# Attention over pairs of heads, with its steps in tables

## The edit

- Heads go in four pairs (DUOS). The context product accumulates head 2m in partitions 0 to 63 and head 2m+1 in 64 to 127, 7 rounds of two products per pair, all 392 columns wide. VB holds both heads' value weights side by side, block by block, so that 4 output products of 130 columns serve two heads (8 of 65 before).
- What runs at each step is read from tables (TILE_STEPS, TURN_STEPS, CONTEXT_STEPS, COPY_STEPS, OUT_STEPS). Scores, turned maxima and three projections share a ring of three banks; tiles for maxima and output products share two slots of two banks.
- The exponentials PT have three buffers in place of two, the third in the space of h1.
- Heads 0 and 1 (BY_LANES) have their maxima turned tile by tile into two rows and copied by ScalarE directly to Qs; heads 2 to 7 take the transfer as before.
- Tiles made directly from the parts: 4 (head 0), not 6. Tokens are turned at step 3, not 6.
- The last pair's division and addition become eight fused operations of 64 columns, each followed by its statistics.
- Fillers: 4 after the first projections, 6 before head 1's tiles, 2 in the norm ahead of the first expert stage, 3 not 2 while it waits for its stacks, and 6 not 4 after the last output products.

Where functions were rewritten, only the new side stands here; blank lines are left out.

```diff
@@ -36,16 +36,27 @@
 HEADS, R = 8, 32
 KT = 7
 TK = TOK // KT
-ROUNDS = (KT + 1) // 2
-DIRECT = 6
+DUOS = HEADS // 2
+SLOTS = 3
+BOTH = 2 * (D + 1)
+DIRECT = 4
 POOL_KEYS = (0, 2, 4, 5)
-FIRST_HALVES = 8
-TURN_LATER, LAST_LATER = 1, 2
-KEYS_AFTER = (1, 6)
-TURN0_AFTER = (5, 0)
-TURN1_STEP = (0, 2)
+BY_LANES = 2
+FIRST_STEP = -4
+TILE_STEPS = (-4, -4, -4, -4, -3, -1, -1, 2, 4, 4, 6, 8, 9, 9, 11, 13,
+              15, 15, 17, 19, 21, 22, 25, 26, 27, 29, 31, 33, 38, 39, 41, 42)
+TURN_STEPS = (-2, 5, 10, 16, 22, 29, 35, 45)
+PROJECTION_STEPS = (-4, -4, -2)
+VALUE_STEP = 3
+CONTEXT_STEPS = ((8, 10, 13, 16, 20, 20, 25),
+                 (28, 28, 34, 34, 34, 36, 40),
+                 (44, 44, 44, 48, 48, 48, 48),
+                 (55, 56, 56, 56, 56, 56, 56))
+COPY_STEPS = (25, 40, 50, 56)
+OUT_STEPS = (46, 51, 53, 56)
 LOWEST = -44.0
-WARM_START, WARM_WEIGHTS, WARM_CONSTANTS, WARM_ROWS, WARM_STACKS = 11, 3, 2, 4, 2
+WARM_START, WARM_WEIGHTS, WARM_CONSTANTS, WARM_ROWS, WARM_STACKS = 11, 3, 2, 4, 3
+WARM_PARTS, WARM_KEYS, WARM_SUM = 4, 6, 6
 HG = 4
 E0, E1 = 4, 8
...
+        first_layers = sb("first_layers", [128, 2 * E0, HALF])
+        h1 = first_layers[:, :, :].rearrange("p (e h) n -> p e h n", h=2)
...
-        QZ = sb("QZ", [128, 2, 2, HALF], F32R)
+        QZ = sb("QZ", [128, 2, HALF], F32R)
-        VB = sb("VB", [128, HEADS, D + 1])
-        PT = sb("PT", [TK, 2, KT, HALF])
+        VB = sb("VB", [128, DUOS, BOTH])
+        PT = [*(sb(f"PT{n}", [TK, KT, HALF])[:, :, :] for n in range(2)), first_layers[0:TK, 0:KT, :]]
...
@@ -238,45 +250,34 @@
-        MAX_BANKS, SCORE_BANKS, OUT_BANK = (0, 2), (4, 5), 7
-        CTX_BANK = [6] * (HEADS - 2) + [3, 0]
+        MAX_SLOTS, SCORE_BANKS, CTX_BANK = ((0, 1), (2, 3)), (4, 5, 7), 6
...
+        QK_BANKS = (0, 1, 2)
+        STEPS = range(FIRST_STEP, HEADS * KT + 1)
+        def at_step(steps, s):
+            return [n for n, step in enumerate(steps) if step == s]
+        ORDER, SLOTTED = [], []
+        for s in STEPS:
+            if 0 <= s < HEADS * KT:
+                ORDER.append(("score", s))
+            ORDER += [("turn", n) for n in at_step(TURN_STEPS, s)] + [("project", n) for n in at_step(PROJECTION_STEPS, s)]
+            SLOTTED += [("tile", k) for k in at_step(TILE_STEPS, s)] + [("out", m) for m in at_step(OUT_STEPS, s)]
+        RING_AT = {item: i for i, item in enumerate(ORDER)}
+        SLOT_AT = {item: i for i, item in enumerate(SLOTTED)}
+        def ring_bank(kind, n):
+            return SCORE_BANKS[RING_AT[kind, n] % len(SCORE_BANKS)]
+        def slot(kind, n):
+            return MAX_SLOTS[SLOT_AT[kind, n] % 2]
+        X1_BANK, LOGIT1_BANK, OUTT_BANK, PAIR_BANKS, SPREAD_BANKS, SUM1_BANK, IDLE_BANK = 0, 1, 7, (2, 3, 4, 5), (0, 7, 2, 3), 6, 5
...
+            for m in range(DUOS - 1):
+                pool.wait_ge(max_done, SLOT_AT["out", m] + 1)
+                for h in range(2):
+                    if m == h == 0:
+                        pool.wait_ge(out_started, 1)
+                    else:
+                        pool.wait_ge(added, 2 * m + h)
+                    values = part[:, m % 2, :, :, :].rearrange("p b (t h) d -> p (b t) h d", h=2)[:, :, h, :]
+                    nc.gpsimd.tensor_tensor(OUT[:, :, :], OUT[:, :, :], values, ALU.add).then_inc(added, 1)
...
+            def projected(n):
+                scalar.wait_ge(ring_full, RING_AT["project", n] + 1)
+                nc.scalar.activation(parts(n, 1)[0], bank(ring_bank("project", n)), ACT.Copy).then_inc(qk_hi, 1)
+                nc.scalar.activation(whole[:, n, :], bank(ring_bank("project", n)), ACT.Copy).then_inc(ring_done, 1)
             def max_rows(n):
+                turned = P[:, ring_bank("turn", n), :]
+                scalar.wait_ge(ring_full, RING_AT["turn", n] + 1)
+                if n < BY_LANES:
+                    nc.scalar.activation(Qs[3 * R:3 * R + 2, n, :], turned[0:2, 0:HALF], ACT.Copy).then_inc(ring_done, 1)
+                else:
+                    if n >= BY_LANES + 2:
+                        scalar.wait_ge(max_in[n - 2], 16)
+                    nc.scalar.activation(mT[:, n % 2, :], turned[0:2 * NT, 0:T], ACT.Copy).then_inc(ring_done, 1)
+            def exponentials(s):
+                n, u = divmod(s, KT)
+                scalar.wait_ge(ring_full, RING_AT["score", s] + 1)
+                nc.scalar.activation(PT[n % SLOTS][:, u, :], P[0:TK, ring_bank("score", s), 0:HALF], ACT.Exp, scale=float(D) ** -0.5)\
+                  .then_inc(ring_done, 1)
+            def context_out(m):
+                scalar.wait_ge(av_done, m + 1)
+                if m >= 2:
+                    scalar.wait_ge(max_full, SLOT_AT["out", m - 2] + 1)
+                nc.scalar.activation(CT[:, m % 2, :], bank(CTX_BANK), ACT.Copy).then_inc(ctx_done, 1)
+            def values_in():
+                scalar.wait_ge(xv_full, 1)
+                scalar.wait_ge(cleared, 3)
+                nc.scalar.activation(XV[:, :, 0:D - 1], P[0:TK, XV_BANK, 0:KT * D].rearrange("p (j d) -> p j d", d=D)[:, :, 0:D - 1],
+                                     ACT.Copy).then_inc(xv_done, 1)
+            for s in STEPS:
+                if 0 <= s < HEADS * KT:
+                    exponentials(s)
+                for n in at_step(TURN_STEPS, s):
+                    max_rows(n)
+                for n in at_step(PROJECTION_STEPS, s):
+                    projected(n)
+                if s == VALUE_STEP:
+                    values_in()
+                for m in at_step(COPY_STEPS, s):
+                    context_out(m)
             scalar.wait_ge(outT_full, 1)
...
                     last = mm(P[h * D:(h + 1) * D, VO_BANK, 0:HEADS * D], A("fold", D), A("vo", D))
                 last.then_inc(vo_full, 1)
-            norm(MOE0, gate_sums, 0)
+            norm(MOE0, gate_sums, 2)
...
             norm(ATT, token_rows, 2)
             pe.wait_ge(normed, 2 * ATT + 2)
+            def projection(dst, n, g):
                 rows = slice(0, D) if n == 0 else slice((n - 1) * D, n * D)
                 weights = A("qw" if n == 0 else "kw").rearrange("p (g n) -> p g n", g=2)
+                return mm(dst, weights[rows, g, :], xhat[rows, :])
             for n in range(3):
+                projection(bank(QK_BANKS[n]), n, 0).then_inc(qk_full, 1)
+            busy(WARM_PARTS, CTX_BANK)
+            def ring_free(kind, n):
+                at = RING_AT[kind, n]
+                if at >= len(SCORE_BANKS):
+                    pe.wait_ge(ring_done, at - len(SCORE_BANKS) + 1)
+                elif SCORE_BANKS[at] == HT_BANK:
+                    pe.wait_ge(out_started, 1)
+            def slot_free(kind, n):
+                at = SLOT_AT[kind, n]
+                if at >= 2:
+                    pe.wait_ge(max_done, at - 2 + 1)
+            def stack_in(n):
+                pe.wait_ge(queries_in[n], 16 * 3)
+                pe.wait_ge(keys_in[n], 16 * 3)
+            def max_tile(k):
+                n, t = divmod(k, NT)
+                slot_free("tile", k)
+                if k == NT:
+                    busy(WARM_KEYS, CTX_BANK)
+                if n > 0 and t == 0:
+                    stack_in(n)
+                for c in range(2):
+                    dst = P[0:T, slot("tile", k)[c], 0:HALF]
+                    if k < 2:
+                        pe.wait_ge(qk_lo[0], min(2 * k + c + 1, 3))
+                    if k < DIRECT:
+                        pairs = ((0, KH), (0, KL), (1, KH))
+                        for i, (q, key) in enumerate(pairs):
+                            if k == 0:
+                                pe.wait_ge(apart, q + 1)
+                                pe.wait_ge(qk_hi if key is KH else qk_lo[0], c + 2)
+                            last = mm(dst, QZ[:, q, t * T:(t + 1) * T], key[:, 0, c * HALF:(c + 1) * HALF], i == 0, i == len(pairs) - 1)
+                    else:
+                        last = mm(dst, Qs[0:3 * R, n, t * T:(t + 1) * T], Ks[0:3 * R, n, c * HALF:(c + 1) * HALF])
+                last.then_inc(max_full, 1)
             def max_turn(n):
                 pe.wait_ge(mhl_ready, n + 1)
+                ring_free("turn", n)
+                turned = P[:, ring_bank("turn", n), :]
+                if n < BY_LANES:
+                    for t in range(NT):
+                        last = nc.tensor.transpose(turned[0:2, t * T:(t + 1) * T], mhl[:, n % 2, 2 * t:2 * t + 2].bitcast(F32), A("ident", T)[:, 0:T])
                 else:
+                    last = nc.tensor.transpose(turned[0:2 * NT, 0:T], mhl[:, n % 2, :].bitcast(F32), A("ident", T)[:, 0:T])
+                last.then_inc(ring_full, 1)
+            def project(n):
+                ring_free("project", n)
+                projection(bank(ring_bank("project", n)), n, 1).then_inc(ring_full, 1)
+            def score(s):
+                n, u = divmod(s, KT)
                 if u == 0:
+                    if n < BY_LANES:
+                        pe.wait_ge(ring_done, RING_AT["turn", n] + 1)
+                    else:
```

(191 more changed lines are left out.)

74 lines of the change are left out of this document (5 added, 69 removed).

## The program it belongs to

```python
q = jnp.einsum('btd,hrd->bhtr', x, Q)
k = jnp.einsum('bud,hrd->bhur', x, K)
scores = jnp.einsum('bhtr,bhur->bhtu', q, k) / sqrt(d)
attn = jax.nn.softmax(scores, axis=-1)
ctx = jnp.einsum('bhtu,bud->bhtd', attn, x)
out = jnp.einsum('bhtd,hde->bte', ctx, VO)
...
h = h + _L1_attn_ref(_layernorm(h, axis=-1), L1_attn_Q, L1_attn_K, L1_attn_VO)
```

## The kernel as it stood

| | us |
|---|---|
| time, median of 3 runs (range) | 137.93 (137.63 to 138.63) |
| profiled execution, its own time | 137.77 |
| its span on the slowest core | 135.9 |
| cores' spans | 134.3 to 135.9 |
| TensorE (PE) busy, fillers included | 124.8 (92%) |
| fillers within that | 19.7 |
| VectorE (DVE) busy | 75.1 (55%) |
| ScalarE (ACT) busy | 69.2 (51%) |
| GpSimd (POOL) busy | 29.1 (21%) |

### Its profile

How to read it: one execution, slowest core, us unless ns; L and a number is a source line. 1 busy time by engine, 2 the same in 40 slices (tenths; PEclk the granted TensorE clock), 3 DMA queues, 4 the chain that set the end, 5 groups by cost and what they waited for, 6 DMA issues and landing times.

```text
span 135.9 us, 2072 instructions; the slowest of 8 cores (134.3 to 135.9 us)
## 1 busy us (share of the span) xinstructions
PE 124.8 (92%) x679; PEld 66.6 (49%) x679; DVE 75.1 (55%) x201; ACT 69.2 (51%) x160; POOL 29.1 (21%) x41
## 2 busy tenths in 40 slices
PE   7989999878899998999899999999999999989960
PEld 2347625435554464675664546464545345446530
DVE  0284574926954345599955767585856010357460
ACT  3004797586795158505755645545555675027500
POOL 8940030605100010952800002020201020300300
PEclk9999999999999999999999999999999999999999
DMA  2999910000000000671651013140000000000002
GB/s 45 265 275 282 256 36 2 0 2 0 0 0 5 0 0 21 158 219 44 179 133 38 12 45 89 33 106 1 0 1 2 1 5 0 5 0 0 0 5 89
DMA packets 3979, 8.00 MB, mean 59 GB/s; under 512 B 1052, under 2 KB 2332, under 8 KB 3968
## 3 DMA queue, kind: packets, MB, share of 16 engines
q1 hardware_dynamic: 3440, 6.51, 18.2%
q0 software_dynamic: 384, 1.20, 3.4%
q10 hardware_dynamic: 144, 0.15, 0.4%
HBM read 3.92 MB, written 0.30 MB: 31 GB/s over the span
## 4 chain that ended last, share of the span: by engine, by line
PE 66%; DVE 11%; ACT 10%; DMA 6%; issue 2%; SPq 1%; DVEq 0%; ACTq 0%
PE P L586 64%; DMA XF<-xf 6%; ACT rs L415 2%; ACT rs L417 2%; DVE nmx L1236 1%; DVE xhat L1105 1%; ACT sq L425 1%; ACT L432 1%; DVE eb3r L1142 1%; DVE above L1176 1%; SPq L311 1%; ACT act L457 1%; DVE tokens L1062 1%; DVE gate_below L1171 1%; ACT tokens L445 0%
## 5 line engine op out<-in xcount | busy, mean ns | idle before, releaser
L1236 DVE TENSOR_REDUCE nmx<-P 98x1 f32<-98x784 f32 x32 | 30.9, 974 | 14.2 <-PE P L586 13.6
L556 ACT ACTIVATE PT<-P 112x392 f32<-112x392 f32 x56 | 25.7, 493 | 18.0 <-PE P L586 17.9
L586 PE MATMUL P<-PT,XV 112*64 112x392 f32 (+1 forms) x128 | 25.1, 475 | 0.0
L586 PE MATMUL P<-Qs,Ks 98*112 98x392 f32 x56 | 21.2, 396 | 0.0
L586 PE MATMUL P<-zeros 128*128 128x512 bf16 x63 | 19.7, 425 | 1.3 <-DVE zeros L1019 1.0
L586 PE MATMUL P<-Ks,Qs 96*98 96x392 f32 x52 | 17.0, 351 | 0.1
L586 PEld LDWEIGHTS P<-Qs,Ks 98*112 98x112 f32 x56 | 9.4, 175 | 14.4 <-ACT PT L556 12.6
L398 POOL TENSOR_TENSOR OUT<-OUT,part 98x256 f32<-98x256 f32 x7 | 5.1, 727 | 45.7 <-DVE part L1255 45.7
L586 PEld LDWEIGHTS P<-PT,XV 112*64 112x64 f32 x128 | 6.5, 135 | 8.5 <-issue 8.4
L586 PEld LDWEIGHTS P<-zeros 128*128 128x128 bf16 x63 | 5.8, 108 | 8.5 <-issue 3.6
L586 PEld LDWEIGHTS P<-Ks,Qs 96*98 96x98 f32 x52 | 8.3, 165 | 1.7 <-DVE nmx L1236 1.4
(11 more groups left out here) (209 smaller groups left out, 177.7 us busy)
## 6 DMA issues: line engine op xcount, KB each, us to landing
Qs<-QH SPq DMA_DIRECT2D x16, 49.0 KB, 1.9
Ks<-KH POOLq DMA_DIRECT2D x8, 98.0 KB, 2.8
Ks<-KH SPq DMA_DIRECT2D x8, 98.0 KB, 2.2
weights_moe<-table_moe SPq DMA_DIRECT2D x1, 640.5 KB, 11.3
XT<-xt SPq DMA_DIRECT2D x2, 294.0 KB
XF<-xf SPq DMA_DIRECT2D x2, 294.0 KB, 7.8
weights_att<-table_att SPq DMA_DIRECT2D x1, 544.5 KB, 12.6
weights_mid<-table_mid SPq DMA_DIRECT2D x1, 516.5 KB, 9.2
```

The lines of the kernel that those rows point to most:

```text
L556: nc.scalar.activation(PT[:, n % 2, u, :], P[0:TK, score_bank(k), 0:HALF], ACT.Exp, scale=float(D) ** -0.5).then_inc(exp_done, 1)
L586: return nc.tensor.matmul(dst, lhsT, rhs, start=start, stop=stop, **more)
L1236: nc.vector.tensor_reduce(nmx[:, n % 2, t:t + 1], P[0:T, b0:b0 + 2, 0:HALF], AX.XY, ALU.max, negate=True).then_inc(max_done, 1)
```

## Expected

TensorE was taken to bound the kernel from 65.9 to 118.7 us. Savings of 6.1 us less 2.8 us of added costs gave 3.3 us net, perhaps 0.3 more: 134.3 us predicted, range 132.6 to 136.6.

## Timing with the edit

The edit saved 3.7% of the run time.

The changed kernel took 133.01 us (median of 4 runs, 132.15 to 134.47) beside 137.78 us for the kernel before (median of 4 runs, 137.63 to 138.63). The ratio of the runs is 0.9626 with a 95% interval of 0.9578 to 0.9674, so it is faster by 3.7%, or about 5 us.

The account below looks back on a forecast made before the run.

Parts of the forecast that it names:

- TensorE sets the pace: Attention stage, 65.9 to 118.7 us: the chain of waits holds almost only TensorE, so work taken out of it counts.
- Output products: Attention stage: four products per pair of heads instead of four per head, about 1.0 us per pair, saving 3.4 us.
- Context products without the split last round: Attention stage: 3.5 full pairs at 3.0 us per head against 2.6 plus 0.6; 1.0 us saved for eight heads.
- Two tiles fewer made directly from the parts: Heads 0 and 1: eight products fewer net, at 0.21 us each, saving 1.7 us.
- Six fillers: Ahead of head 1's tiles: fillers at about 0.31 us each add 1.9 us.
- 0.6 us idle at the last seven scores: Last seven scores, ahead of the last context: paced by exponentials, leaving some 0.6 us idle as a cost.
- The tail: End of the kernel: eight fused updates replace two wide VectorE operations, costing 0.3 us.
- 0.3 us for rows of maxima without a transfer: Heads 0 and 1: rows made without a transfer give perhaps 0.3 us more gain.
- The opposite case: Hand-placed steps: TensorE waits 0.03 us at each of 56; with output products costing as before, 139.5 us; slower, chance 0.08.

## Afterwards

### Why the prediction was right, and where its terms were wrong

The direction and the size held: 134.3 us was forecast, with a range of 132.6 to 136.6, and 133.0 measured. The reading that TensorE sets the pace in this stage, so that the work taken out of it is the gain, was right. But the sum came out near the truth by luck: terms that were too high made up for one that was missed.

**The main cause** of the measured gain is that context products stand in fewer, longer groups, together with a third bank that lets scores run ahead meanwhile. A context product is a narrow float32 product (64 output rows). Each group of them costs 0.33 us beyond its own work, by the starts of products, and there are 13 groups up to the end of the context instead of 30. From the first score product to the last context product TensorE took 48.32 us instead of 55.63. The fewer groups are 5.3 to 5.6 us of these 7.3. With the rounds taken apart again (26 groups) the changed kernel took 137.95 us, all of the gain lost, of which 1.1 us was a new wait for a copy. With the groups kept but two banks instead of three in the ring that scores share, it took 137.79 us, also all of it lost, to waits for exponentials. In the kernel before, rounds placed by twos with two banks took 137.01 us: 4.6 us were due and 0.8 came. So neither part gives the gain alone, though the kernel before with both parts and nothing else was not run. The two losses can't be added: each part is worth some 4.8 us only while the other is there.

- **Output products, forecast at 3.4 us saved.** Right in kind, too high. They took 5.22 + 0.92 = 6.1 us on TensorE before and 2.47 + 1.11 = 3.6 after: 2.6 us saved. Split again in the changed kernel, they made it slower by 1.5 us. The forecast took the last 0.92 us for every head, which includes the lag to the result; within the attention stage their records start 0.087 us apart (eight records 0.70 us).
- **Context products without the split last round, forecast at 1.0 us.** 2.6 us were saved there, and 2.3 more in scores and maxima, but for another reason. A head's last round, half as long as the others, took 0.49 us where a full one took 0.81, and both hold 0.15 us that is paid once per group. What is left, 0.34, is half of the 0.66 that a further full round adds, so the split cost nothing in itself. The forecast compared the busy times of full and half rounds without looking at what the starts on either side of them did. This is the step that failed, by some 4 us.
- **Two tiles fewer made directly from the parts, forecast at 1.7 us.** Nothing. Head 1's other tiles need its stacked keys, and these landed too late to start any sooner: the first product on them starts at 60.56 us before and 60.59 after. The direct tiles before had filled that time with useful work, and after it two tiles fewer were done. The first score product starts 0.73 us later.
- **Six fillers, charged with 1.9 us.** Nothing again: they stand in that same wait. Without them the kernel took 145.12 us, since the clock fell to half on seven of eight cores of the profiled execution, while the core that kept it was as fast as with them. They are no cost but a condition.
- **0.6 us idle at the last seven scores.** It didn't come: no idle time is shown there.
- **The tail, charged with 0.3 us.** It was 0.9 us: from the last context copy to the first turn of the result 3.13 us instead of 2.65, and from there to the result 10.46 instead of 10.07. In this last part, 0.3 us is that the four turns now wait for the fused operations one by one: they take 0.68 us from the first to what follows them, instead of 0.37.
- **0.3 us for rows of maxima without a transfer.** Not seen: what precedes the scores is set by the keys' transfer, and the turns of maxima grew from 0.20 to 0.72 us among the scores.
- **The opposite case, steps that leave TensorE waiting.** It didn't happen with three banks (0.17 us shown idle). It is just what happened with two.

As a check on core 1: 7.3 us off from the first score product to the last context product, less 0.7 for the later start of the first and 0.9 for the tail, is 5.7 us, and the last result started 130.82 - 125.12 = 5.7 us earlier.

### What to carry to other kernels

When TensorE is the bound, read the distance from start to start across a change of product kind, not only the busy time of each kind: here every group of narrow float32 products cost 0.33 us, about as much as two score products. Group such products, but give the engine that drains the others a bank more, or the gain turns into waits. And before a filler is counted as a cost, see whether it stands in a wait; if it does, it costs nothing and may hold the clock.

### What the runs showed of the hardware that was not expected

- The price of entering and leaving is tied to float32 and 64 output rows together. Products with the same 64 rows in the reduced format started 0.05 us apart with no such gap ahead or behind, and float32 with 112 rows had none ahead either.
- Without the six fillers TensorE paused for 1.6 to 1.8 us on every core. A clock of 0.50 came with it for 34 us on core 7, 27 on core 2, 14 on cores 1, 3, 5 and 6, 10 on core 0, and not at all on core 4, in the same execution. It made the slowest core 14 us longer than the one that escaped.
- An output product of 130 columns started its next record after 0.111 us, one of 65 after 0.087.
